# First attention: the products with V placed between the two score tiles for the maxima on TensorE

### Which function is being tuned?

```python
q = (decoder_feature @ Wq.T).reshape(b, t, 32, 4).transpose(0, 2, 1, 3)
k = (encoder_feature @ Wk.T).reshape(b, n, 32, 4).transpose(0, 2, 1, 3)
v = (encoder_feature @ Wv.T).reshape(b, n, 16, 8).transpose(0, 2, 1, 3)
att = softmax(einsum('bhtd,bhnd->bhtn', q, k) * scale, axis=-1)
att = att.reshape(b, 16, 2, t, n)
att = att[:, :, 0] - lam * att[:, :, 1]
out = einsum('bhtn,bhnd->bhtd', att, v)
```

### What was edited?

Within each step k, the second `score_a` tile is issued behind `times_v` instead of ahead of it. Nothing else changes: the same instructions, waits and counts on every engine.

```diff
                     late = (k - TURN_LAG) % B_TILES
                     if late % 4 == 0:
                         if k >= TURN_LAG:
                             turn_o(b, late // 4)
                         elif not first:
                             turn_o(b - 1, late // 4)
-                    if not last:
-                        score_a(b + 1, (s + 1) % SLOTS, 2 * k + 1)
                     if k == PV_LAG:
                         pe.wait_ge(v_loaded[s], (turn + 1) * 16)
                     if k >= PV_LAG:
                         times_v(b, s, k - PV_LAG, last)
                     elif not first:
                         times_v(b - 1, (s - 1) % SLOTS, B_TILES - PV_LAG + k, False)
+                    if not last:
+                        score_a(b + 1, (s + 1) % SLOTS, 2 * k + 1)
                     if k == MAX_AT[0] and not last:
                         turn_max(b + 1, 0)
```

### What does the profiler show before the change?

How to read it: one execution, slowest core, us unless ns; L and a number is a source line. 1 busy time by engine, 2 the same in 40 slices (tenths; PEclk the granted TensorE clock), 3 DMA queues, 4 the chain that set the end, 5 groups by cost and what they waited for, 6 DMA issues and landing times.

```text
span 655.5 us, 17128 instructions
## 1 busy us (share of the span) xinstructions
PE 568.6 (87%) x6594; PEld 381.2 (58%) x6594; DVE 451.7 (69%) x1054; ACT 345.6 (53%) x511; POOL 205.4 (31%) x169
## 2 busy tenths in 40 slices
PE   4776999998999999536986899997999799999684
PEld 3442334333344433436984688886888688888581
DVE  6676899997799994478755765664566456666554
ACT  2334677776677779310333665654565446565340
POOL 4195010100101001444000454544354435454241
PEclk9777999999899999555997999998999889999967
DMA  7232232353132000710000000000000000000002
GB/s 192 72 86 64 75 83 66 92 185 78 55 73 63 3 2 4 226 31 0 1 2 32 19 2 19 2 19 4 18 2 18 4 1 3 2 2 2 1 1 64
DMA packets 39813, 27.32 MB, mean 42 GB/s; under 512 B 6088, under 2 KB 36664, under 8 KB 39608
## 3 DMA queue, kind: packets, MB, share of 16 engines
q1 hardware_dynamic: 37824, 25.31, 13.6%
q10 hardware_dynamic: 1912, 0.89, 0.5%
HBM read 15.20 MB, written 7.34 MB: 34 GB/s over the span
## 4 chain that ended last, share of the span: by engine, by line
PE 72%; DVE 15%; issue 6%; ACT 4%; POOL 1%; ACTq 1%; DMA 0%; DVEq 0%; POOLq 0%
PE ps L736 10%; PE ps L945 8%; PE ps L786 8%; PE ps L965 7%; PE ps L766 5%; PE ps L1005 4%; PE ps L951 4%; DVE nmax L1367 3%; PE ps L983 3%; PE ps L984 2%; DVE onehot L1488 2%; PE ps L996 2%; PE ps L985 2%; PE ps L986 2%; PE ps L924 2%
## 5 line engine op out<-in xcount | busy, mean ns | idle before, releaser
L1367 DVE TENSOR_REDUCE nmax<-ps 128x2 f32<-128x512 f32 x256 | 166.1, 688 | 26.1 <-PE ps L736 21.0
L672 POOL TENSOR_TENSOR pclo<-pclip 128x1024 f16<-128x1024 f32 x64 | 123.8, 1935 | 139.9 <-DVE pclip L1583 139.9
L1161 ACT ACTIVATE pexp<-ps 128x1024 f32<-128x1024 f32 x128 | 130.0, 1027 | 52.1 <-PE ps L766 49.9
L736 PE MATMUL ps<-kaug,qaug 128*128 128x256 bf16 x512 | 93.3, 288 | 13.6 <-DVE nmax L1367 7.7
L1583 DVE TENSOR_SCALAR pclip<-pclip 128x1024 f32<-128x1024 f32 x64 | 47.0, 734 | 62.4 <-ACT pclip L1266 62.3
L786 PE MATMUL ps<-pexp,vbuf 128*9 128x256 f32 x1024 | 80.3, 387 | 0.8 <-ACT mT L1105 0.5
L1266 ACT ACTIVATE pclip<-ps 128x1024 f32<-128x1024 f32 x64 | 65.7, 1026 | 26.0 <-PE ps L965 23.0
L983 PE MATMUL ps<-v,pclip 128*128 128x65 f16 x512 | 69.2, 196 | 2.7 <-DVE on L1555 2.0
L736 PEld LDWEIGHTS ps<-kaug,qaug 128*128 128x128 bf16 x512 | 37.2, 100 | 58.0 <-DVE nmax L1367 36.0
L984 PE MATMUL ps<-v,pclip 128*128 128x64 f16 x512 | 68.8, 196 | 0.0
L986 PE MATMUL ps<-v,pclo 128*128 128x65 f16 x512 | 68.5, 195 | 0.0
(11 more groups left out here) (235 smaller groups left out, 1061.0 us busy)
## 6 DMA issues: line engine op xcount, KB each, us to landing
qk_dram<-parts SPq DMA_DIRECT2D x90, 64.0 KB, 2.1
qaug<-qk_dram SPq DMA_DIRECT2D x32, 96.0 KB
kaug<-qk_dram SPq DMA_DIRECT2D x30, 96.0 KB
w<-in_L_ffn_w SPq DMA_DIRECT2D x1, 2048.0 KB, 8.5
vbuf<-vp SPq DMA_DIRECT2D x8, 144.0 KB, 2.4
wkv<-in_L_xattn_Wkv SPq DMA_DIRECT2D x1, 1024.0 KB, 5.7
out<-x SPq DMA_DIRECT2D x4, 256.0 KB, 2.3
cx<-in_ctx SPq DMA_DIRECT2D x1, 896.0 KB, 7.7
```

What stands on the lines that cost most here:

```text
L672: nc.gpsimd.tensor_tensor(pclo[m % RING_B][:], pclip[m % RING_B][:], clip_hi_of(m), ALU.subtract).then_inc(s_low, 1)
L736: mm = nc.tensor.matmul(ps[:, BANK_A[a % 2], SEQ * t:SEQ * t + SEQ], qaug[s][:, g, P * t:P * t + P], kaug[s][:, g, r, :], start=True, stop ...
L1161: nc.scalar.activation(pexp[k % PRING][:], ps[:, bank:bank + 2, :].rearrange("p r (n t) -> p r n t", n=TPB), ACT.Exp, scale=SCALE_A).then_ ...
L1367: nc.vector.tensor_reduce(nmax[g // HALF][:, :, r, g % HALF], ps[:, BANK_A[a % 2], :].rearrange("p (t n) -> p t n", t=TPB), AX.X, ALU.max, ...
```

### How long did it take before?

| what | value |
|---|---|
| median of 3 runs | 657.54 us (655.39 to 657.56) |
| the profiled execution | 657.31 us, span 655.5 us |
| TensorE matmul busy over the span | 568.6 us, 87% |
| VectorE busy over the span | 451.7 us, 69% |
| stretch 125 to 150 us (steps of the first attention) | PE 24.86, DVE 23.38, ACT 18.62 of 25.00 us busy, granted clock 1.00 |
| stretch 75 to 240 us: `score_a` weight loads waited for VectorE's reduces | 18.6 us in 78 waits |
| same stretch: VectorE's reduces waited for `score_a` | 9.5 us in 18 waits |
| same stretch: `score_b` waited for the exponential | 22.0 us in 50 waits |

### Faster or slower?

Run time went up by 2.1%.

| what | before | after |
|---|---|---|
| median of four runs | 657.55 us (655.39 to 657.76) | 670.54 us (669.44 to 672.98) |
| ratio, 95% interval | | 1.021 (1.0175 to 1.0245) |
| profiled execution's span | 655.5 us | 667.7 us |
| one batch of the first attention | 25.37 us | 27.46 us |

The kernel became 13.0 us slower, above the range that was forecast. The new order lengthens a steady batch of the first attention by 2.1 us; times seven that is 14.6 us. In the two profiled executions the seven batches together, from the first `score_b` (54.87 us before, 54.65 after) to the first of the last batch (242.62 and 257.44 us), took 187.8 and 202.8 us, 15.0 us more.

A forecast was written before the change was run, and what follows sets the result against it. TensorE was taken to bound the kernel: 24.8 + 1.7 = 26.5 us a batch against 25.37 us, 1.1 us more, times seven batches 8 us, giving 665.3 us; range 656.5 to 669 us, 8 times in 10.

The forecast's parts named there:

- A cost of 0.1 us for each further change of shape: Each step of the first attention: parting the score tiles exposes a weight load, 0.1 us in 16 steps, 1.6 to 1.7 us a batch.
- TensorE's own work: TensorE in a batch of the first attention: 24.8 us in the old order, 24.8 + 1.7 = 26.5 us in the new.
- The sum: TensorE's estimated batch: 16 steps of 1.42 us, four transpose groups of 0.43 us, two turns of maxima of 0.2 us, 24.8 us.
- the path: First attention: TensorE's 26.5 us sets the batch length, above VectorE's some 24.8 us, 1.1 us more than 25.37 us.
- the waits between the two engines: TensorE's waits for the maxima, removed by more evenly spaced tiles: at most 0.5 us a batch, 3.7 us in seven.
- The rival: Second score tile's weight load hides behind products, waits go: about 654 us; faster by over 0.5% had chance 0.08.
- The later stages are as before: Stages behind the first attention: no change in time.

### Why was the prediction wrong?

The main cause of the 13.0 us is on TensorE. Its array is used in three shapes here: whole (128x128) for the first pass of the scores (`score_a`) and the transposes, in strips of 32 rows for the second pass (`score_b`), and in strips of 32 columns for the products with V and the turns of the maxima. Parting the two tiles of the first pass by the products makes TensorE change shape once more in every step, and each such change costs about 0.10 us in which it starts nothing. With VectorE's reduces halved, so that hardly any maximum is waited for, the changed order took 664.97 us against 649.88 us for the old one, and a steady batch 26.53 us against 24.58. These 1.95 us are most of the 2.09 us that a batch grew by in the full kernel (25.37 to 27.46 us).

Point by point:

- A cost of 0.1 us for each further change of shape, 1.6 to 1.7 us a batch, was foreseen, and is right: the plain step went from 1.42 to 1.52 us, and over a batch it is 16 x 0.105 = 1.68 us. Two matmuls of the first pass take 0.33 us ahead of work in another shape and 0.23 us ahead of the transposes in their own. In the Trainium skill, TensorEngine Tiling (Array Packing), Key Properties, it says: "Mode switching requires drain: Changing tiling mode (not just tile) drains the TensorE". The traces agree in so far as time is lost at each change of mode and none within the 128x128 mode.
- TensorE's own work of 26.5 us a batch in the new order was right (26.53 measured). For the old order 24.8 us was said and 24.58 measured. The sum put 0.2 us on each of the two turns of the maxima a batch. In the new order, where a turn stands behind a score tile, it adds 0.22 us to its step; in the old one it stands behind the products and adds 0.09 us. The turn and the products both use the array as 128x32, and in the old order the turn's weight load starts under them (99.28 us for the load, 99.49 us for the turn). So the turns cost some 0.27 us a batch more than before, and the sum had this at nothing.
- The step that failed is the path: that TensorE's own 26.5 us, "above VectorE's work of some 24.8 us, which then only has more slack", would be the length of a batch. The sum dropped the waits between the two engines (taken as 0.5 us a batch, really 25.37 - 24.58 = 0.79 us) as if a spacing of the tiles that is more even removed them. They did not go; they are 27.46 - 26.53 = 0.93 us a batch in the changed kernel. VectorE's total did leave more slack (busy for 21.73 of 25 us, against 23.38 before, which is some 24 us a batch both times), but comparing totals overlooked the order inside a batch: in every fourth step the second tile now comes behind 0.53 us of transposes and 0.55 us of products, VectorE idles 0.60 us for it, then combines the outputs for 0.70 us, and TensorE waits for the next free bank. With the combination placed between the two reduces in the changed kernel, a batch fell to 26.67 us and the kernel to 666.7 us, beside the forecast of 665.3 us. So 0.93 us x 7 = 6.5 us is what the forecast left out by this step.
- The rival, that the weight load of the second tile would be hidden behind the products and the kernel end near 654 us, is false: the products take 0.55 us up to the start of that tile, as they do ahead of `score_b`, and the tile then takes 0.33 us. In the run with halved reduces the load starts with the tile (118.17 and 118.18 us), not under the products.
- "The later stages are as before" held for their work. In the profiled executions the second attention took 242.5 us after and 245.6 us before (first to last projection). The granted clock was 0.91 in the stretches 420 to 460 and 500 to 540 us of before, so the 1.2 GHz level showed in part of them, and 1.00 after. The changed order with halved reduces took 246.5 us there, with 0.91 in the stretches 460 to 500 and 500 to 540 us, so this isn't tied to the order; it is why the span grew by 12.2 us where the seven batches grew by 15.0.

What was lost a batch, 27.46 - 25.37 = 2.09 us: 1.68 us changes of shape inside the steps, 0.27 us turns of the maxima behind another shape, and 0.14 us more waiting for VectorE. That the cost comes with the change of shape, and not with the products' place or the maxima, is shown: with the reduces halved and the products ahead of both tiles a plain step took 1.42 us, as in the old order. The trace also shows that the load of the new shape isn't started under the work before it. That it waits for the array to drain isn't shown by these runs.

### What carries over to other kernels?

Where small matmuls use TensorE's array in several shapes, count the changes of shape in a loop body before reordering it, and keep equal shapes together: here each cost 0.10 us, 7% of a step, and looked like busy time. When two engines are both nearly full, don't subtract waits because one of them gets slower on average; follow the one step in which the other has its extra work. Before moving a block, look which small operation now gets another neighbour: with the products placed ahead of both score tiles, and nothing left out of the reduces, the kernel took 664.75 us, though plain groups of four steps took 6.34 us as before, since the turns of the maxima now waited for VectorE and the products for what was turned.

### What did the runs show of the hardware?

- A change of data type alone costs nothing here, and a change of shape costs the same with it and without: a tile in bf16 followed by transposes in f32 took 0.23 us for its two matmuls, one followed by products in f32 in column strips or by `score_b` in bf16 in row strips 0.32 to 0.33 us.
- The weight load of the next matmul starts under the one before only where the shape stays. The first load starts 0.11 us ahead of the transposes behind a tile, and with the first matmul (within 0.01 us) where the shape changes.
- The idle time that the profile gives to weight loads misleads here. Line L736 (the first pass of the scores) shows 76.4 us of weight-load idle put down to the reduces after the change and 36.0 us before. In each step of the new order 0.43 us of idle stand ahead of the second tile's load just because the products run. With the reduces halved, when the steps show no wait, 31.3 us of such waits were still listed in the stretch from 75 to 240 us, against 51.4 us in the changed kernel.
